# Paired fp32 spread matmuls on row tiles, and a reordered start, in a fused attention and expert kernel

### What is the reference?

```python
def layer(x):                                   # x: (4, 1024, 128), fp32
    n = layernorm(x)
    q, k, v = (heads(n @ w.T) for w in (wq, wk, wv))          # 16 heads of 8
    scores = einsum('bhld,bhlwd->bhlw', q, windows(k)) / sqrt(8)   # 7 places
    conn = softmax(gelu_mlp(pos))               # (16, 7), from the weights alone
    fw = softmax(scores) * conn
    fw = fw / (fw.sum(-1) + 1e-9)
    x = x + merge(einsum('bhlw,bhlwd->bhld', fw, windows(v))) @ wo.T + bo
    t = layernorm(x)
    top_w, top_e = top_k(softmax(t @ gate_w + gate_b), 2)     # renormalised
    return x + sum_k top_w[k] * ((silu(t @ w1[top_e[k]]) * (t @ w3[top_e[k]])) @ w2[top_e[k]])
```

### What was edited?

The weights of the softmax stay one fp32 tensor (`fwT`); the low part and its write are gone. A spread is a matmul of 32 rows at its own row position of the array, and two places go to two neighbouring PSUM banks (`ps_pair`) as a pair; there is one such pair of banks, so each pair waits for the product of the pair before. VectorE multiplies two places in one instruction, both for Q times K (places 4 to 6 of `ORDER` are GpSimd's) and for V. GpSimd adds the two products of the first two pairs, so the output projection takes five units and not seven. One plus the exponential of the gap is made by ScalarE, and a product of the gate by GpSimd. The reciprocal of the softmax goes to PSUM. In the start, K is projected ahead of Q, Q times K waits for K of the next chunk and not for its Q and V, the connection network's stages come earlier, the loads of x from the third chunk on wait for the network's load, and four matmuls of zeros run before the first weights have landed.

```diff
-        first = [(ident[:], ident_in), *((wqkv[:, j, :], w) for j, w in enumerate((wqT, wkT, wvT)))]
+        first = [(ident[:], ident_in), *((wqkv[:, j, :], w) for j, w in enumerate((wkT, wqT, wvT)))]
...
-        POOL_J = (3, 5, 6)
-        QLEAD = 1
+        PAIRS = ((0, 1), (2, 3), (4, 5), (6,))
+        LASTS = WIN - FIRSTS
+        UNITS = [0, 2, 0, 1, 2]
...
+        def windows(t, c, js):
+
+            b, o = cols(c)
+            one = t[:, b, o + ORDER[js[0]]:o + ORDER[js[0]] + CH]
+            part, col = one.ap
+            return bass.AP(one.tensor, one.offset, [list(part), [2, len(js)], list(col)])
...
-                if c == 3:
+                if c == 2:
+                    sp.wait_ge(conn_loaded, CONN)
+                if c == 4:
                     for dst, src in small:
...
+            nc.gpsimd.memset(fwT[:], 0.0)
...
+            def add(c, n):
+
+                pool.wait_ge(pv_ready, len(PAIRS) * c + n + 1)
+                nc.gpsimd.tensor_tensor(pv[:, 2 * n, :], pv[:, 2 * n, :], pv[:, 2 * n + 1, :], ALU.add).then_inc(sums_ready, 1)
+
+            def weight_2(c):
+
+                pool.wait_ge(weight_1, c + 1)
+                nc.gpsimd.tensor_tensor(x2n[:, c % 2, :, D + 1], gap_exp[:, c % 2, :], x2n[:, c % 2, :, D], ALU.mult).then_inc(weights_ready, 1)
...
-                on(qk, i + 2, 3)
+                on(qk, i + 2, 4)
+                on(add, i, 0)
                 on(ln2, i - 1)
                 on(weigh, i + 1)
+                on(add, i, 1)
                 on(qk, i + 2, 5)
                 on(qk, i + 2, 6)
+                on(weight_2, i - 2)
...
-                    act.wait_ge(pv_ready, WIN * (c - CPS * KEEP + 2))
-                dst = [queriesT[:, c % 3, :], keysT[:, b, PAD + o:PAD + o + CH], valsT[:, b, PAD + o:PAD + o + CH]]
+                    act.wait_ge(pv_ready, len(PAIRS) * (c - CPS * KEEP + 2))
+                dst = [keysT[:, b, PAD + o:PAD + o + CH], queriesT[:, c % 3, :], valsT[:, b, PAD + o:PAD + o + CH]]
...
-                    act.wait_ge(spread_done, WIN * c)
-                nc.scalar.activation(fwT_hi, ps_fw[0:WH, :], ACT.Copy, scale=conn_col[:]).then_inc(fwT_hi_ready, 1)
+                    act.wait_ge(spread_done, len(PAIRS) * c)
+                nc.scalar.activation(fwT[0:WH, :], ps_fw[0:WH, :], ACT.Copy, scale=conn_col[:]).then_inc(fwT_ready, 1)
...
+                for t in range(NT):
+                    one, two = (best[:, c % 2, t, k:k + 1] for k in range(K))
+                    last = nc.scalar.activation(gap_exp[:, c % 2, t:t + 1], one, ACT.Exp, scale=-1.0, bias=two)
+                last.then_inc(gap_made, 1)
+                act.wait_ge(gap_made, c + 1)
+                nc.scalar.activation(one_plus[:, c % 2, :], gap_exp[:, c % 2, :], ACT.Identity, bias=1.0).then_inc(gap_exp_ready, 1)
...
             for i in STEPS:
                 on(scoresT_out, i + 1)
+                if i == -1:
+                    exp(0)
                 on(qkv_out, i + 4)
                 on(x2nT_out, i - 2)
-                on(exp, i + 1)
+                if i >= 0:
+                    on(exp, i + 1)
+                on(ln2, i - 1)
                 on(w_hi_out, i + 1)
                 on(gap_out, i - 2)
+                on(fwT_out, i + 1)
                 on(xnT_out, i + 5)
-                on(fwT_out, i + 1)
-                on(ln2, i - 1)
                 on(ln1, i + 6)
+                if i == -6:
+                    connect_1()
                 if i == -5:
-                    connect_1()
+                    connect_2()
                 if i == -4:
-                    connect_2()
-                if i == -2:
                     connect_3()
...
+            def qk(c, pair):
+                js = PAIRS[pair]
+                if pair == 0:
                     dve.wait_ge(pads_zero, 1)
 
-                    dve.wait_ge(qkv_ready, 3 * (c + 2 if c % CPS < CPS - 1 else c + 1))
-                if c and j < FIRSTS:
-                    dve.wait_ge(scored, 2 * c - 1)
-                elif c:
-                    dve.wait_ge(scored, 2 * c)
-                nc.vector.tensor_tensor(prod[:, j, :], queriesT[:, c % 3, :],
-                                        keysT[:, b, o + w:o + w + CH], ALU.mult).then_inc(qk_ready, 1)
+                    dve.wait_ge(qkv_ready, 3 * (c + 1) + (1 if c % CPS < CPS - 1 else 0))
+                    if c:
+                        dve.wait_ge(scored, 2 * c - 1)
+                nc.vector.tensor_tensor(prod[:, js[0]:js[-1] + 1, :],
+                                        queriesT[:, c % 3, :].rearrange("p (a n) -> p a n", a=1).to_broadcast([P, len(js), CH]),
+                                        windows(keysT, c, js), ALU.mult).then_inc(qk_ready, 1)
...
-                link(nc.vector.reciprocal(inv_den[:], denom[:]))
+                link(nc.vector.reciprocal(inv_den, denom[:]))
...
-            def fwT_rest(c):
-                dve.wait_ge(fwT_hi_ready, c + 1)
-                nc.vector.scalar_tensor_tensor(out=fwT_lo, in0=ps_fw[0:WH, :], scalar=conn_col[:], in1=fwT_hi.bitcast(F32),
-                                               op0=ALU.mult, op1=ALU.subtract).then_inc(fwT_ready, 1)
...
-                link(nc.vector.tensor_scalar(one_plus[:], gap_exp[:, c % 2, :], 1.0, None, ALU.add))
-                link(nc.vector.reciprocal(x2n[:, c % 2, :, D], one_plus[:]))
-                nc.vector.tensor_tensor(x2n[:, c % 2, :, D + 1], gap_exp[:, c % 2, :], x2n[:, c % 2, :, D], ALU.mult).then_inc(weights_ready, 1)
-
-            def pvs(c, w):
-                b, o = cols(c)
-                n = WIN * c + w
+                nc.vector.reciprocal(x2n[:, c % 2, :, D], one_plus[:, c % 2, :]).then_inc(weight_1, 1)
+
+            def pvs(c, pair):
+                js = PAIRS[pair]
+                n = len(PAIRS) * c + pair
                 dve.wait_ge(spread_done, n + 1)
-
-                if n >= PVS:
-                    dve.wait_ge(wo_done, n - PVS + 1)
-                nc.vector.tensor_tensor(pv[:, n % PVS, :], ps_exp[n % 2][:], valsT[:, b, o + w:o + w + CH],
+                if c or pair >= 2:
+                    at = len(UNITS) * c + [-1, 0, 1, 2][pair]
+                    dve.wait_ge(wo_done, at)
+                slot = 2 * (pair % 2)
+                nc.vector.tensor_tensor(pv[:, slot:slot + len(js), :], ps_pair[:, 0:len(js), :], windows(valsT, c, js),
                                         ALU.mult).then_inc(pv_ready, 1)
...
             for i in STEPS:
-                if i == -1:
+                on(pvs, i, 0)
+                on(residual, i - 1)
+                on(ln2, i - 1)
+                if i >= 0:
+                    on(qk, i + 2, 0)
+                on(softmax_a, i + 1)
+                if i < 0:
+                    on(qk, i + 2, 0)
+                on(pvs, i, 1)
+                on(qk, i + 2, 1)
+                on(ln1, i + 6)
+                on(softmax_b, i + 1)
+                on(pvs, i, 2)
+                on(gate, i - 2)
+                on(pvs, i, 3)
+                on(choices, i - 2)
+                on(weights, i - 2)
+                if i == -6:
+                    connect_1()
+                if i == -5:
+                    connect_2()
+                if i == -4:
+                    connect_3()
+                    connect_4()
+                if i == -3:
+                    connect_5()
                     connect_6()
-                for w in range(WIN):
-                    on(pvs, i, w)
-                    on(qk, i + 2 + (w + QLEAD) // WIN, (w + QLEAD) % WIN)
-                    if w == 0:
-                        on(residual, i - 1)
-                        on(ln2, i - 1)
-                    if w == 1:
-                        on(ln1, i + 6)
-                        on(softmax_a, i + 1)
-                    if w == 4:
-                        on(softmax_b, i + 1)
-                        on(gate, i - 2)
-                    if w == 5:
-                        on(choices, i - 2)
-                    if w == 6:
-                        on(weights, i - 2)
-                on(fwT_rest, i + 1)
-                if i == -5:
-                    connect_1()
-                if i == -4:
-                    connect_2()
-                if i == -3:
-                    connect_3()
                     consts()
-                if i == -2:
-                    connect_4()
-                    connect_5()
...
+            pe.wait_ge(zero_ready, 1)
+            for n in range(4):
+                nc.tensor.matmul(ps_pair[:, n % 2, :], zero_rows[:, 0:P], fwT[:], start=True, stop=True)
...
-            def spread_w(c, w):
-                if w == 0:
+            def spread_pair(c, pair):
+                n = len(PAIRS) * c + pair
+                if pair == 0:
                     pe.wait_ge(fwT_ready, c + 1)
-                n = WIN * c + w
-                if n >= 2:
-                    pe.wait_ge(pv_ready, n - 1)
-                nc.tensor.matmul(ps_exp[n % 2][:], spread[:, w, :], fwT_hi, start=True, stop=False)
```

(163 more changed lines are left out.)

14 lines of the change are left out of this document (5 added, 9 removed).

### What does the profiler show before the change?

How to read it: one execution, slowest core, us unless ns; L and a number is a source line. 1 busy time by engine, 2 the same in 40 slices (tenths; PEclk the granted TensorE clock), 3 DMA queues, 4 the chain that set the end, 5 groups by cost and what they waited for, 6 DMA issues and landing times.

```text
span 456.8 us, 8103 instructions
## 1 busy us (share of the span) xinstructions
PE 370.1 (81%) x2330; PEld 297.1 (65%) x2330; DVE 283.4 (62%) x843; ACT 199.9 (44%) x408; POOL 260.1 (57%) x296
## 2 busy tenths in 40 slices
PE   1845998999898889405399999999999999999800
PEld 1312565776676778304288888888888888788700
DVE  2666779799999987489554444444444444444245
ACT  3743433543232332239055555555555555455400
POOL 3543696685494561139536666666666666666300
PEclk9977798999998999756599999999999999999965
DMA  8462110002202200100101111111111111111079
GB/s 226 104 180 103 47 30 18 0 2 71 69 2 69 63 21 19 41 24 0 30 24 49 48 48 48 48 48 47 48 48 48 48 48 47 42 48 48 29 239 318
DMA packets 26951, 28.44 MB, mean 62 GB/s; under 512 B 3680, under 2 KB 21344, under 8 KB 26912
## 3 DMA queue, kind: packets, MB, share of 16 engines
q1 hardware_dynamic: 21520, 17.75, 13.5%
q0 software_dynamic: 4544, 9.39, 7.4%
q10 hardware_dynamic: 848, 0.80, 0.7%
HBM read 18.98 MB, written 8.95 MB: 61 GB/s over the span
## 4 chain that ended last, share of the span: by engine, by line
PE 60%; DVE 23%; DMA 5%; issue 4%; POOL 3%; ACT 3%; SPq 1%; DVEq 0%; POOLq 0%; ACTq 0%
PE ps_att L1102 13%; PE ps_fw L1093 6%; PE ps_att L1011 5%; PE ps_proj L948 4%; PE ps_proj L1084 4%; PE ps_exp L1084 3%; PE ps_exp L1086 3%; PE ps_proj L1085 3%; PE ps_exp L1085 3%; PE ps_proj L1086 3%; DVE values L778 3%; DVE attn_mem L704 3%; DVE attn_mem L857 2%; DMA xn_mem<-token_rows,slot_meta 2%; PE ps_exp L1002 2%
## 5 line engine op out<-in xcount | busy, mean ns | idle before, releaser
L461 POOL DMA_INDIRECT parts<-values,slot_meta x71 | 69.9, 985 | 51.7 <-ACT values L611 50.7
L454 POOL DMA_INDIRECT xn_mem<-token_rows,slot_meta x71 | 69.2, 975 | 26.8 <-issue 21.0
L908 DVE TENSOR_TENSOR soft_b<-soft_a,ps_exp 128x512 f32<-128x512 f32 x71 | 48.8, 688 | 53.5 <-ACT soft_a L598 48.4
L1102 PE MATMUL ps_att<-w_sb,hidT 128*128 x568 | 75.2, 275 | 0.6 <-ACT values L611 0.5
L1102 PEld LDWEIGHTS ps_att<-w_sb,hidT 128*128 128x128 f32 x568 | 69.0, 192 | 0.9 <-issue 0.9
L1011 PEld LDWEIGHTS ps_att<-wo_sb,values 128*128 128x128 f32 x448 | 57.2, 196 | 14.6 <-DVE values L778 7.7
L1011 PE MATMUL ps_att<-wo_sb,values 128*128 128x128 f32 x448 | 61.0, 283 | 3.3 <-DVE values L778 3.0
L598 ACT ACTIVATE soft_a<-ps_proj 128x512 f32<-128x512 f32 x71 | 42.5, 598 | 45.1 <-PE ps_proj L1086 45.1
L604 ACT COPY hidT<-ps_fw 128x512 f32<-128x512 f32 x71 | 41.6, 585 | 38.0 <-PE ps_fw L1093 37.9
L888 DVE CAST hi_mem<-ps_tr 128x128 fp32r<-128x128 f32 x71 | 20.7, 291 | 51.1 <-PE ps_tr L1069 51.1
L778 DVE TENSOR_TENSOR values<-ps_exp,attn_mem 128x512 f32<-128x512 f32 x56 | 37.2, 682 | 14.1 <-PE ps_exp L1003 13.8
(11 more groups left out here) (143 smaller groups left out, 690.7 us busy)
## 6 DMA issues: line engine op xcount, KB each, us to landing
w_raw_mem<-in_w SPq DMA_DIRECT2D x16, 256.0 KB, 3.6
attn_mem<-parts SPq DMA_DIRECT2D x8, 512.0 KB, 7.4
token_rows<-x2n SPq DMA_DIRECT2D x8, 260.0 KB, 3.5
x_tok<-in_x SPq DMA_DIRECT2D x8, 256.0 KB, 6.0
out_y<-x_tok SPq DMA_DIRECT2D x8, 256.0 KB, 5.3
xn_mem<-token_rows,slot_meta POOLq DMA_INDIRECT x71, 2.5
parts<-values,slot_meta POOLq DMA_INDIRECT x71, 2.3
w_raw_mem<-in_conn ACTq DMA_DIRECT2D x1, 504.9 KB, 7.5
```

The lines of the kernel that those rows point to most:

```text
L454: nc.gpsimd.indirect_dma_start(out=xg[r], out_offset=None, in_=token_rows[:, :], in_offset=bass.IndirectOffsetOnAxis(ap=slot_meta[:, s, 0: ...
L461: nc.gpsimd.indirect_dma_start(out=parts[:, :], out_offset=bass.IndirectOffsetOnAxis(ap=slot_meta[:, s, 2:3].bitcast(U32), axis=0), in_=y[ ...
L908: nc.vector.tensor_tensor(hid[:, r % 2, :], sil[:, r % 2, :], ps_up[r % 2][:], ALU.mult).then_inc(hid_ready, 1)
L1102: last = nc.tensor.matmul(ps_y[:, 0:D], hidT[:, r % 2, j * P:(j + 1) * P], w2_sb[:, bass.ds(e, 1), j, :].rearrange("p a d -> p (a d)"), st ...
```

### What were the times without the change?

| What | Before |
|---|---|
| time, median of 3 runs | 458.7 us (456.74 to 460.92) |
| the profiled execution: time, span | 458.67 us, 456.8 us |
| first spread matmul starts (end of the fill) | 48.70 us |
| last product with V starts | 180.3 us |
| busy over the whole span: PE, VectorE, GpSimd, ScalarE | 81%, 62%, 57%, 44% |

### What did the forecast say?

The prediction took VectorE to bound the attention's steps, TensorE close behind. Savings of 13 us over six full steps, 4 in the fill and 1 in the drain gave 458.7 - 18 = about 441 us, between 430 and 453.

### Faster or slower?

The edit cost 6.8% of the run time.

The changed kernel takes 494.25 us (median of four runs, 487.84 to 499.09) against 459.31 us for the kernel before on the same chips. The ratio is 1.068, with a 95% interval of 1.061 to 1.075: slower, where faster was forecast. The profiled execution took 492.60 us, with a span of 490.6.

A forecast was written before the change was run, and what follows sets the result against it.

The forecast's parts named there:

- VectorE's work falls from 16.5 to some 15.0 us a step: Attention's steps: VectorE's busy time, 16.51 us, drops to some 15.0 or a little less by merged products and no low-part write.
- nine tenths of two single ones: VectorE in a step: assumed price of a double product, saving about 0.4 us each for V and for Q times K.
- Four spreads of 0.99 us take TensorE below VectorE: TensorE in a step: drops two output units, 2 x 0.89 us, spreads each pair in about 0.99, falling below VectorE.
- A step falls to about 15.6 us, with some waiting as before: Attention's steps: from 17.8 to about 15.6 us each, some waiting left, 13 us over six full steps.
- The way to slower: Attention's steps: one pair of banks and TensorE's order make 19 us steps, about 465 us; 0.07 slower by over 1%.
- GpSimd's additions: In the slower case, TensorE's fixed order stands behind GpSimd's two new additions, of about 1.34 us.
- 4 us in the fill: Before the first spread, 48.70 us long: 4 us saved by moving the connection network and shortening Q times K's wait.
- 1 us in the drain: End of the attention's steps: 1 us saved, the output units still ending the chain.
- the same sorting and experts: Sorting and experts: the same work as before.

### Why the prediction failed

**The main cause.** The paired spreads and the order that came with them lose 37 to 41 us: the kernel took 494.25 us with the whole change (490.22 without its two longest runs), and 453.35 us with its new start alone put on the old kernel. The larger part of that is TensorE's clock, the rest is waiting. In the changed kernel TensorE waits in every step, by its fixed order, for VectorE's second Q times K, while VectorE waits at the start of the step for a spread that stands behind output matmuls on TensorE. At full clock (2.4 GHz) this makes a step 19.55 us long instead of 17.8 to 17.9. In the waits the granted clock falls to 0.50 (1.2 GHz), so that three steps took 23.1 to 26.8 us. With four matmuls of zeros a step put into that one wait, the clock stayed at 1.00 in five of the six steps that had them and the kernel took 470.81 us: 23 us back. With TensorE's order changed and zeros in the waits left, it took 460.70 us, another 7 to 10.

The steps, from the first spread to the last residual, in the profiled executions; the time in the third column is that execution's own:

| Kernel | Steps, us | Time, us |
|---|---|---|
| before | 134.3 | 458.67 |
| with the change's start alone | 132.2 | 451.92 |
| the whole change | 170.5 | 492.60 |
| the change, zeros in TensorE's wait | 147.1 | 466.46 |
| the change, two moves in TensorE's order | 153.4 | 472.90 |
| the change, two moves and zeros | 143.6 | 459.20 |

What follows the steps takes 271.8 to 274.1 us in all six.

**VectorE's work falls from 16.5 to some 15.0 us a step: right, and too little.** It fell to 13.42. A double product with V takes 1.22 us, nine tenths of two single ones as forecast; a double Q times K takes 1.52 us, three quarters of two.

**Four spreads of 0.99 us take TensorE below VectorE: the price was right, the comparison was not made.** A pair takes 1.06 us, so the four spreads of a step take 4.2 us. But the fourteen fp32r matmuls that they replace started 0.23 to 0.24 us apart when they ran back to back at full clock, as in these rows of the kernel before (start, duration, engine, line), some 3.3 us in all:

```profile
103.73 0.40 PE L1003 MATMUL ps_exp<-lo_mem,spread 112*128 112x512 f32 x1
103.97 0.40 PE L1002 MATMUL ps_exp<-hi_mem,spread 112*128 112x512 f32 x1
104.20 0.39 PE L1003 MATMUL ps_exp<-lo_mem,spread 112*128 112x512 f32 x1
```

The spreads gained nothing on TensorE and cost about half of what the two output units saved (2 x 0.89 us): TensorE is busy for 16.96 us in the step at full clock, VectorE for 13.42.

**A step falls to about 15.6 us, with some waiting as before: this is the step that failed.** It took the busy time of the engine thought busiest, VectorE, added the old waiting, and left the order of two engines out. TensorE's busy time alone, 16.96 us, was above it. The trace before had shown TensorE idle for 0.9 us in a step (busy for 16.85 of 17.80). With one pair of banks and the new order, TensorE's wait was 2.59 us and VectorE's 4.83 us, in one loop through both engines. That the order is a cause was shown by changing TensorE's order only, in two moves (the first scores later; the next chunk's first spread ahead of the transposes and the last scores): the kernel took 473.57 us, 17 to 21 less. The table shows where, as the time from a step's first product with V to the next step's; a star marks a step with a mean clock under 0.95.

| Kernel | Third step | Fourth | Fifth, without projections | Seventh, without Q times K |
|---|---|---|---|---|
| before | 17.9 | 18.1 | 17.8 | 13.7 |
| with the change's start alone | 18.4 | 17.8 | 17.7 | 13.7 |
| the whole change | 19.6 | 26.8* | 25.4* | 19.3* |
| the change, zeros in TensorE's wait | 19.6 | 19.0 | 19.0 | 18.9* |
| the change, two moves in TensorE's order | 20.5* | 18.7 | 17.3 | 19.7* |
| the change, two moves and zeros | 19.4 | 19.1 | 17.3 | 18.8* |

At full clock the moves made the steps without projections 1.6 us shorter than zeros alone left them, under the kernel before; the steps with projections stayed 0.7 to 1.5 us above it.

**The clock was taken as given.** The stretch before had a granted clock of 1.00, and the forecast kept it without saying so. The fall cost more than the longer step itself: 23 of the 37 to 41 us came back with the zeros.

**The way to slower was named, with a step of 19 us and 465 us.** Its first half was right: spreads and products take turns, and a step at full clock takes 19.55 us. The waiting was not behind GpSimd's additions, though: in that step the second output unit starts at 101.3 us, and its addition had ended at 99.5. And 465 us leaves out the clock; with the clock held by zeros the kernel took 470.81 us.

**4 us in the fill, 1 us in the drain, and the same sorting and experts: right but for the drain.** With the new start alone the first spread starts 4.5 us sooner and the kernel takes 5.4 us less, with full clock from 45.5 to 82.4 us, where the kernel before had 0.92 and 0.90 in its first two stretches; with the whole change the fill is only 2.6 us shorter. The drain became longer: its first step, the seventh, takes 19.3 us against 13.7.

What stays open is why the kernel with two moves and zeros, at 460.70 us, is still 7.4 us behind the start alone. Some 5 us of it lie in the seventh step (18.8 us against 13.7, at a granted clock of 0.82), and the first four steps are 1.0 to 2.5 us longer each. In those the zeros leave TensorE almost no idle time, so they may cost something themselves; whether the seventh step is held by the clock or by its waits was not tested. Nor was it shown why the clock fell in one wait of 2.59 us and not in the equal one a step before.

### What carries over to other kernels?

When a change takes work off the engine that bounds a pipeline, follow one step's chain through the engines' fixed orders before believing the new busy sum: each wait for another engine's last product, placed ahead of work that is ready, can close a loop. If the engine that gets the wait is TensorE, price the step at both levels of its clock: here it fell in a wait of 2.59 us. A cheap test for a clock loss is to fill the wait with matmuls of zeros: if the kernel gets faster from added work, and the granted clock rises with it, the clock was a cause. And compare steps that hold the same work: a step of 17.34 us that has no projections says little about one of 19.55 that has them.

### What did the runs show of the hardware?

Filling a wait of 2.59 us with useless fp32 matmuls held the granted clock at 1.00 through the first five of the six steps that had them (0.91 in the sixth) and took the kernel from 494.25 to 470.81 us. The fall itself was not regular: in one such wait the clock fell to 0.50, after the equal wait a step before it stayed at 1.00, and the changed kernel's times ranged from 487.84 us, at a mean clock of 0.862, to 499.09 us, at 0.840. Nor is a lower clock always paid for: in the kernel before, a step at 0.90 took 17.90 us, as long as its neighbour at 1.00.

A 32-row fp32 matmul of 512 columns took 1.05 us alone and 1.06 us beside another one on a neighbouring row tile, into another bank. One such pair is thus no cheaper than four fp32r matmuls over 112 rows, which started 0.23 to 0.24 us apart when back to back in the kernel before.
